# Expert FFN of a fused attention and mixture-of-experts kernel: transposed down products in 512-token f32r steps

### Which function is being tuned?

```python
def attn(x):                       # x: layernormed, b x 1024 x 128; 16 heads of 64, chunks of 64 tokens
    q, k, v = silu(x @ Wq.T), silu(x @ Wk.T), x @ Wv.T
    lr, wd = sigmoid(x @ Wlr.T) * BASE_LR, sigmoid(x @ Wbeta.T) * BASE_WD   # means over each chunk
    def step((W_in, W_out), chunk):
        p_q = softmax(einsum('bnhd,bDhd->bnhD', qi, W_in), axis=1)          # over the chunk's tokens
        o = einsum('bnhD,bDhd->bnhd', p_q, W_out)
        p = softmax(einsum('bnhd,bDhd->bnhD', ki, W_in), axis=1)
        grad_out = einsum('bnhD,bnhd->bDhd', -p, vi)
        a = einsum('bDhd,bnhd->bnhD', W_out, vi)
        g_z = -(p * a - p * sum(p * a, -1, keepdims=True))
        grad_in = einsum('bnhd,bnhD->bDhd', ki, g_z)
        return (wi * W_in - li * grad_in, wo * W_out - lo * grad_out), o
    return scan(step, (W_in_init, W_out_init), chunks) @ Wo.T

def ffn(x):                        # 8 experts, hidden 512, dense; the gate is zero for experts not kept
    probs = softmax(x @ Wr + br)
    gate = probs * keep            # keep: the most probable expert and those with cumulative probability below 0.8
    h = relu(einsum('bth,ehf->betf', x, W1) + b1)
    y = einsum('betf,efh->beth', h, W2) + b2
    return einsum('bte,beth->bth', gate, y)

xn = layernorm(x)                  # x: 8 x 1024 x 128, f32
out = x + attn(xn) + ffn(xn)
```

### What does the change do?

The experts' outputs are now computed transposed (output features on the partitions, 512 tokens in the columns). `up` makes one 128-row block for 512 tokens. ScalarE applies bias and relu twice to the same bank, once into f32 and once into an f32r tile, the high part; GpSimd subtracts the two for the low part. `down` is three f32r products into `b_exp`, accumulated over the four blocks of an expert; VectorE adds the second bias and multiplies by the gate in one operation, with the gate of an expert broadcast over all partitions by a DMA through a DRAM tensor, and GpSimd sums the experts in `ffnT`. At slot 58 and after the last unit `ffnT` is transposed back on TensorE and added to `res`. The second weights are split in high and low parts like the first; only four experts are held at a time, and the other four are loaded, split and written over them from slot 27 on. The experts start at slot 6, with one up a slot and two in eight slots. The work that makes the second group's normalized input, rates and gates stands in earlier slots.

```diff
-        w1_s = [sb("w1_hi", [P, E, F], F32R), sb("w1_lo", [P, E, F], F32R)]
-        w2_s = sb("w2_s", [P, E, FT, D])
+        w1_s = [sb("w1_hi", [P, HELD, F], F32R), sb("w1_lo", [P, HELD, F], F32R)]
+        w2_s = [sb("w2_hi", [P, HELD, FT * D], F32R), sb("w2_lo", [P, HELD, FT * D], F32R)]
         wo_s = sb("wo_s", [P, PAIRS, D])
-        b2_s = sb("b2_s", [P, D])
+        b2_s = sb("b2_s", [D, E])
...
-        gate = sb("gate", [P, TILES, E])
-        gateT = sb("gateT", [P, L])
+        gate = sb("gate", [P, GT, E])
+        gateT = sb("gateT", [E, L])
...
-        hbuf = sb("hbuf", [P, 2, FT, TOK])
+        LAG = 3
+        h_full = sb("h_full", [P, LAG, GTOK])
+        h_s = [sb("h_hi", [P, LAG, GTOK], F32R), sb("h_lo", [P, LAG, GTOK], F32R)]
+        GATE_RING = 3
+        gate_cols = sb("gate_cols", [P, GATE_RING, GTOK])
+        gated = sb("gated", [P, GTOK])
+        ffnT = sb("ffnT", [P, GROUPS, GTOK])
+        gate_rows = nc.dram_tensor("gate_rows", (GROUPS, E, GTOK), F32).ap()
...
-        SPLIT += [(w1[e], [t[:, e] for t in w1_s]) for e in range(E)]
+        SPLIT += [(w, [t[:, e % HELD] for t in parts]) for e in range(E)
+                  for w, parts in ((w1[e], w1_s), (w2[e].rearrange("(t f) d -> f t d", f=P), w2_s))]
         QKV_SPLITS = 6
+        HELD_FREE_SLOT = 27
...
-        FFN_SLOT = 3
+        FFN_SLOT = 6
+        DOUBLE_SLOTS = 18, 20, 28, 34, 42, 44, 52, 54
         PROJ_SLOT = 3
-        UPS = STEPS * E * 2
+        BLOCKS = E // HELD
+        UPS = GROUPS * E * FT
         FULL = (STEPS - 1) * STEP_UNITS + PROJ_SLOT
-        EXTRA = 1
         SLOTS = UNITS + 2
 
         def ups_by(slot):
 
-            left = UPS - (UNITS - FFN_SLOT)
-            return min(max(slot - FFN_SLOT, 0) + max(left - EXTRA * max(UNITS - slot, 0), 0), UPS)
+            return min(max(slot - FFN_SLOT, 0) + sum(n < slot for n in DOUBLE_SLOTS), UPS)
 
         def ups_at(slot):
             return range(ups_by(slot), ups_by(slot + 1))
 
-        def ys_at(slot):
-
-            return [i - 2 for i in ups_at(slot) if i >= 2] + ([UPS - 2, UPS - 1] if slot == UNITS else [])
+        def downs_at(slot):
+
+            first_done = next(n for n in range(SLOTS) if ups_by(n) == UPS)
+            return [i - LAG for i in ups_at(slot) if i >= LAG] + (list(range(UPS - LAG, UPS)) if slot == first_done else [])
+
+        def experts_at(slot):
+
+            return [i // FT for i in downs_at(slot) if i % FT == FT - 1]
+
+        def slot_of_up(i):
+            return next(n for n in range(SLOTS) if i in ups_at(n))
+
+        def ffn_of(i):
+
+            block, g, e, ft = i // (GROUPS * HELD * FT), i // (HELD * FT) % GROUPS, i // FT % HELD, i % FT
+            return g, block * HELD + e, ft
...
+        def splits_at(slot):
+
+            n = slot - 1
+            if 0 <= n < 2 * HELD:
+                return [QKV_SPLITS + n]
+            m, kind = divmod(slot - HELD_FREE_SLOT, FT)
+            if 0 <= m < HELD and kind < 2:
+                return [QKV_SPLITS + 2 * (HELD + m) + kind]
+            return []
...
-        T_SLOT, LOGITS_SLOT, ROUTE_SLOT = 17, 19, 25
-        SPREAD_SLOT = (1, 26)
-        EXP_SLOT = (1, 26)
-        GATE_T_SLOT = (7, 34)
-
-        LN_AT = {(10, 3): 0, (11, 1): 1, (11, 2): 2, (12, 1): 3, (14, 1): 4, (14, 2): 5, (15, 1): 6, (15, 2): 7, (16, 1): 8}
-        RATE_AT = {(20, 3): 0, (21, 1): 1, (21, 2): 2}
-        GATES_AT = ({(1, 1): 0, (1, 2): 1, (2, 1): 2, (2, 2): 3, (2, 3): 4, (3, 1): 5, (5, 1): 9, (5, 2): 10, (5, 3): 11,
-                     (6, 0): 12},
-                    {(26, 1): 0, (26, 2): 1, (27, 1): 2, (27, 2): 3, (28, 1): 4, (28, 3): 5, (30, 3): 9, (31, 1): 10,
-                     (31, 2): 11, (31, 3): 12})
-
-        GUESS_SLOT = 12
-        POOL_GATES_SLOT, POOL_GATE_LINKS = (4, 29), (6, 7, 8)
-
-        SIDE_READ_BY = [(rates_ready, 1), (rates_ready, 1), (tanh_lr_ready, 2), (rates_ready, 2)]
+        T_SLOT, LOGITS_SLOT, ROUTE_SLOT = 10, 12, 13
+        SPREAD_SLOT = (1, 18)
+        EXP_SLOT = (1, 14)
+        GATE_T_SLOT = (9, 25)
+
+        LN_AT = {(4, 3): 0, (5, 1): 1, (5, 2): 2, (6, 1): 3, (8, 1): 4, (8, 2): 5, (9, 1): 6, (9, 2): 7, (10, 1): 8}
+        RATE_AT = {(13, 1): 0, (13, 2): 1, (13, 3): 2}
+        GATES_AT = ({(1, 1): 0, (1, 2): 1, (2, 1): 2, (2, 2): 3, (2, 3): 4, (3, 1): 5, (7, 1): 9, (7, 2): 10, (7, 3): 11,
+                     (8, 0): 12},
+                    {(14, 1): 0, (14, 2): 1, (15, 1): 2, (15, 2): 3, (15, 3): 4, (16, 1): 5, (20, 1): 9, (20, 2): 10,
+                     (20, 3): 11, (21, 1): 12})
+
+        GUESS_SLOT = 7
+        POOL_GATES_AT = {4: (0, 6), 5: (0, 7), 6: (0, 8), 17: (1, 6), 18: (1, 7), 19: (1, 8)}
+        FFN_ADD_SLOT = (58, UNITS)
...
-            eng.wait_ge(zeros_set, 1)
-            for dst, src in ((w2_s[:], w2.rearrange("e (t f) d -> f e t d", f=P)), (b2_s[0:E], b2)):
-                eng.dma_start(dst, src).then_inc(out_load, 16)
+            eng.dma_start(b2_s[:], b2.rearrange("e d -> d e"), allow_slow_non_contiguous=True).then_inc(b2_load, 16)
             load_x(1)
-            for n in range(LANDED + RING, len(SPLIT)):
+            HELD_SPLITS = QKV_SPLITS + 2 * HELD
+            for n in range(LANDED + RING, HELD_SPLITS):
                 load_weights(n)
 
+            def store_gate_rows(g):
+                eng.wait_ge(gateT_ready, g + 1)
+                eng.dma_start(gate_rows[g], gateT[0:E, g * GTOK:(g + 1) * GTOK]).then_inc(gate_rows_stored, 16)
+                eng.wait_ge(gate_rows_stored, 16 * (g + 1))
+
+            def load_gate_cols(q):
+                g, e = expert_of(q)
+                if q >= GATE_RING:
+                    eng.wait_ge(y_used, q - GATE_RING + 1)
+                eng.dma_start(gate_cols[:, q % GATE_RING], gate_rows[g, e:e + 1].broadcast_to([P, GTOK]))\
+                    .then_inc(gate_cols_load[q % GATE_RING], 16)
+
+            store_gate_rows(0)
+            for q in range(GATE_RING):
+                load_gate_cols(q)
+            for n in range(HELD_SPLITS, HELD_SPLITS + RING):
+                load_weights(n)
+            load_gate_cols(GATE_RING)
+            store_gate_rows(1)
+            for q in range(GATE_RING + 1, GROUPS * E):
+                load_gate_cols(q)
+                m = q - GATE_RING - HELD + 1
+                if 0 < m < HELD:
+                    for kind in range(2):
+                        load_weights(HELD_SPLITS + 2 * m + kind)
...
+            def sum_expert(q):
+                g, e = expert_of(q)
+                if e == 0:
+                    return
+                eng.wait_ge(y_used, q + 1)
+                eng.tensor_tensor(ffnT[:, g], ffnT[:, g], gated[:], ALU.add).then_inc(ffnT_ready, 1)
+
+            def lo_h(i):
+
+                eng.wait_ge(h_ready, i + 1)
+                if i >= LAG:
+                    eng.wait_ge(down_mm, i - LAG + 1)
+                eng.tensor_tensor(h_s[1][:, i % LAG], h_full[:, i % LAG], h_s[0][:, i % LAG].bitcast(F32), ALU.subtract)\
+                    .then_inc(h_lo_ready, 1)
...
+                for i in ups_at(slot - 1):
+                    lo_h(i)
+                for q in experts_at(slot - 1):
+                    sum_expert(q)
+                if slot in POOL_GATES_AT:
+                    gates(*POOL_GATES_AT[slot])
                 if slot == 0:
                     split_lo(QKV_SPLITS - 1)
-                if 1 <= slot <= E:
-                    split_lo(QKV_SPLITS + slot - 1)
+                for n in splits_at(slot):
+                    split_lo(n)
...
-                _, e, half = ffn_of(i)
+                _, e, ft = ffn_of(i)
                 eng.wait_ge(up_mm, i + 1)
 
-                if i // 2 >= 2:
-                    eng.wait_ge(y_mm, 2 * (i // 2) - 2)
-                for n in range(2):
-                    ft = 2 * half + n
-                    op = eng.activation(hbuf[:, e % 2, ft], up_bank(i)[:, n * TOK:(n + 1) * TOK], ACT.Relu,
-                                        bias=b1_s[:, e * FT + ft:e * FT + ft + 1])
+                if i >= LAG:
+                    eng.wait_ge(h_lo_ready, i - LAG + 1)
+                if i >= LAG:
+                    eng.wait_ge(down_mm, i - LAG + 1)
+                for dst in (h_full[:, i % LAG], h_s[0][:, i % LAG]):
+                    op = eng.activation(dst, up_bank(i)[:], ACT.Relu, bias=b1_s[:, e * FT + ft:e * FT + ft + 1])
                 op.then_inc(h_ready, 1)
...
-                step, e, half = ffn_of(i)
-                if step == 0 and half == 0:
-                    eng.wait_ge(lo_rest_ready, QKV_SPLITS - VECTOR_SPLITS + e + 1)
+                g, e, ft = ffn_of(i)
+                if g == 0 and ft == 0:
+                    eng.wait_ge(lo_rest_ready, QKV_SPLITS - VECTOR_SPLITS + 2 * e + 1)
+                if i == GT * FT:
+                    eng.wait_ge(xnT_ready, 3)
...
-                for n in range(2):
-                    f0 = (2 * half + n) * P
```

(178 more changed lines are left out.)

13 lines of the change are left out of this document (6 added, 7 removed).

### Where does the old version spend its time?

How to read it: one execution, slowest core, us unless ns; L and a number is a source line. 1 busy time by engine, 2 the same in 40 slices (tenths; PEclk the granted TensorE clock), 3 DMA queues, 4 the chain that set the end, 5 groups by cost and what they waited for, 6 DMA issues and landing times.

```text
span 277.4 us, 11150 instructions; the slowest of 8 cores (273.3 to 277.4 us)
## 1 busy us (share of the span) xinstructions
PE 264.7 (95%) x4192; PEld 242.6 (87%) x4192; DVE 180.2 (65%) x786; ACT 198.9 (72%) x862; POOL 101.1 (36%) x153
## 2 busy tenths in 40 slices
PE   8879588999999999999999999999999999999996
PEld 6648587899999989999989989999999999999995
DVE  2434778658867868666678657677767677667522
ACT  1467887878867788767877768677777777777761
POOL 2433559553422323232254223323333234224210
PEclk9997999999999999999999999999999999999999
DMA  6999202200000000000000000000000000000000
GB/s 131 210 247 293 66 2 78 78 4 4 4 2 2 5 2 19 2 6 1 5 2 4 0 4 16 8 4 2 4 2 4 2 2 24 4 2 2 4 2 20
DMA packets 6837, 8.82 MB, mean 32 GB/s; under 512 B 1528, under 2 KB 3776, under 8 KB 6784
## 3 DMA queue, kind: packets, MB, share of 16 engines
q1 hardware_dynamic: 5280, 6.82, 9.2%
q10 hardware_dynamic: 1504, 1.29, 1.9%
HBM read 7.59 MB, written 0.52 MB: 29 GB/s over the span
## 4 chain that ended last, share of the span: by engine, by line
PE 86%; DMA 6%; ACT 4%; DVE 1%; issue 1%; ACTq 1%; SPq 0%; DVEq 0%
PE b_exp L607 21%; PE b_up L607 15%; PE b_zm L607 14%; PE b_proj L607 11%; PE b_y L607 8%; PE b_ag L607 7%; PE b_ag L824 5%; DMA states<-in_state_pack 4%; PE b_ag L828 2%; PE b_ag L825 2%; DMA qkT<-in_wkT 2%; ACT ez L529 2%; DVE qkT L989 0%; PE b_exp L653 0%; ACT tanh_s L502 0%
## 5 line engine op out<-in xcount | busy, mean ns | idle before, releaser
L529 ACT ACTIVATE ez<-b_zm,nmax 128x64 f32<-128x64 f32 x256 | 78.6, 318 | 46.5 <-DVE nmax L1037 46.3
L431 POOL TENSOR_TENSOR pz<-ez,erec 128x256 f32<-128x256 f32 x64 | 39.6, 619 | 121.7 <-DVE erec L1082 121.5
L607 PE MATMUL b_exp<-w_s,hbuf 128*128 128x128 f32 x504 | 66.9, 275 | 0.2 <-issue 0.2
L607 PEld LDWEIGHTS b_exp<-w_s,hbuf 128*128 128x128 f32 x504 | 61.6, 191 | 0.8 <-issue 0.6
L529 ACT ACTIVATION_READ_ACCUMULATOR ez<-b_zm,nmax 128x1 f32 x256 | 53.2, 208 | 0.0
L1037 DVE TENSOR_REDUCE nmax<-b_zm 128x4 f32<-128x256 f32 x64 | 27.2, 424 | 39.4 <-PE b_zm L607 39.1
L523 ACT ACTIVATE hbuf<-b_up,front_s 128x256 f32<-128x256 f32 x112 | 48.9, 512 | 0.7 <-PE b_up L607 0.7
L422 POOL TENSOR_TENSOR states<-states,rates 128x256 f32<-128x256 f32 x60 | 37.5, 625 | 28.3 <-PE b_ag L607 24.9
L1052 DVE TENSOR_TENSOR kv<-b_ag,rates 128x256 f32<-128x256 f32 x60 | 25.5, 424 | 19.0 <-PE b_ag L825 15.6
L607 PE MATMUL b_up<-xnT_hi,w_hi 128*128 128x256 f32 x112 | 32.4, 289 | 0.0
L607 PE MATMUL b_zm<-wo_s,states 64*64 64x128 f32 x512 | 28.7, 294 | 3.7 <-DVE qkT L989 2.8
(11 more groups left out here) (153 smaller groups left out, 619.7 us busy)
## 6 DMA issues: line engine op xcount, KB each, us to landing
raw_ring<-in_w SPq DMA_DIRECT2D x6, 256.0 KB, 2.6
res<-in_x SPq DMA_DIRECT2D x2, 256.0 KB, 4.5
qkT<-in_wqT SPq DMA_DIRECT2D x2, 256.0 KB, 5.0
qkT<-in_wkT SPq DMA_DIRECT2D x2, 256.0 KB, 7.1
qkT<-in_wvT SPq DMA_DIRECT2D x2, 256.0 KB, 7.7
wo_s<-in_woT ACTq DMA_DIRECT2D x1, 512.0 KB, 10.8
qkT<-in_w SPq DMA_DIRECT2D x2, 256.0 KB, 6.6
out<-res SPq DMA_DIRECT2D x8, 64.0 KB, 1.6
```

Source lines behind the costliest of these rows:

```text
L431: eng.tensor_tensor(pz[:, r // QUADS % 2, r % QUADS], ez[:, r % 2], erec[:, r % 2].unsqueeze(2).broadcast_to([P, 4, CHUNK]), ALU.mult).the ...
L529: return eng.activation(ez[:, r % 2, n], z_ps[:, n % 2, n // 2], ACT.Exp, bias=nmax[:, r % 2, n:n + 1], accum_out=esum[:, r % 2, n:n + 1])
L607: return eng.matmul(o, a, b, start=start, stop=stop, **kw)
```

### How long did it take before?

| | before |
|---|---|
| time, median of 3 (lowest to highest) | 277.34 us (276.25 to 279.02) |
| the profiled execution's own time | 279.21 us |
| its span, slowest core (all cores) | 277.4 us (273.3 to 277.4) |
| TensorE matmul busy | 264.7 us, 95% |
| ScalarE busy | 198.9 us, 72% |
| VectorE busy | 180.2 us, 65% |
| GpSimd busy | 101.1 us, 36% |
| chain that ended last | PE 86%, DMA 6%, ACT 4%, DVE 1% |

### What did the forecast say?

TensorE was the limit before; after the change TensorE (near 3.56 us a unit) and ScalarE (about 3.5) were both nearly full. Some 58 units at about 3.75 us, about 1 us given back: likeliest 265 us, range 255 to 275; no full sum written.

### Did it help?

Change in run time: +4.7%.

| | changed kernel |
|---|---|
| time, median (lowest to highest) | 290.45 us (289.59 to 293.27) |
| the kernel before, on the same chip | 278.16 us |
| ratio to the kernel before | 1.0469, 95% interval 1.0373 to 1.0565 |
| span of the profiled execution, slowest core | 288.2 us |

What follows compares the result with a forecast made beforehand.

Steps and rivals of the forecast that it cites:

- That TensorE loses 21 us: Whole kernel: cheaper ups, downs and no bias products, less eight added transposes, take 21 us off TensorE, floor near 256 us.
- That ScalarE comes to about 3.5 us a unit: ScalarE over 50 to 250 us: 2.94 us a unit, plus 0.45 for wider relus and 0.1 for weight splits.
- That 58 units then take about 3.75 us each: Some 58 units: both engines nearly full and work uneven, so about 3.75 us each, roughly half of the saving lost.
- 1 us back: End of the kernel: the closing transposes and adds give back about 1 us.
- That slots 3 to 5 lose their filler: Early slots 3 to 5: they lose their filler; no size was given.
- That the low part is only one more operation on an engine a third busy: GpSimd, each unit: the low part of h is one more operation, engine about a third busy; no length given.
- The strongest way to the other side: In-order relus delay next exponentials, low parts precede downs: units stay 4 us, 281 us; slower by over 1% given 0.07.

### Why was the prediction wrong?

265 us had been forecast, and the kernel took 290.45 us against 278.16 us before.

**What made the kernel slower.** The recurrence is worked in 64 slots, and the experts' work, 64 units of an up and a down (1.38 us of TensorE's time each), is filler in them. The main cause is the eight slots that now hold two such units, the double slots. They cost 14.4 us more than the same slots before, 12.3 of it in slots 18, 20, 28, 34, 42 and 44 (33.9 us against 21.7). Of those 12.3 us, 8.3 are TensorE's work of the six second units. Another 5.1 us are its waits: the second up needs the bank that two relus (0.58 us to the start of the next, 0.68 for the last) still read, those relus stand behind the exponentials and copies of the unit, and the next unit's scores stand behind the second up. What an ordinary slot saves, 0.2 us, comes off. With one of the two relus left out the waits fell to 1.4 us, the six slots to 30.5 us and the kernel to 283.4 us.

The places that the work came from gave little back. From slot 3 to slot 8 TensorE had three ups and four downs less than before, an estimated 6 us by their 0.71 and 0.98 us in the trace of the kernel before, and the slots ended 2.1 us earlier. From slot 61 to the end it had five ups and four downs less, and the stretch took 18.4 us in both kernels; with the low part left out, which the last down waits for, it took 15.9 us.

**What the place of a second unit costs.** With the low part of h left out in both, the kernel took 288.1 us with the double slots where the change has them and 280.95 us with all eight behind slot 50, where the second up has its own bank and the projections' work has ended. That pair shows what the double slots before 51 cost by their place, 7 us: a second unit costs 2.2 us there and 1.1 us behind. How much of it is the bank and how much ScalarE's lighter load behind slot 50 the pair doesn't separate. In the complete kernel the move showed the same up to slot 51, which began at 219.6 us, 14.6 us ahead of the changed kernel; but 8.3 us of that are TensorE's work put off, as 45 of the 64 units were done and not 51. The lead over the kernel before, 6.4 us, says little: 3.1 us of it are a shorter start, and that kernel had done 48 units.

**Why the move didn't help the complete kernel.** It took 301.8 us. The double slots right behind another took 7.2 to 8.9 us each, those with a single one ahead of them 4.4 to 5.1. With the low part left out besides, all eight took 4.2 to 4.6 us. So there it is GpSimd's subtraction, 1.29 us for each unit and made a slot late behind pz, that the down products wait for: 11.3 us of waits in the profile, with a mean granted clock of 0.89, against 1.00 without the low part. A second unit in a slot is dear in this form in two ways: through one bank and two relus in the middle, through the low part where double slots are dense.

**That TensorE loses 21 us.** Mis-sized. The 512-column f32r matmul was right (0.23 us). But ordinary slots got shorter by 0.17 to 0.21 us, and by 0.2 to 0.44 us with attention; over a period of eight slots that is 30.7 to 28.9 us, 0.23 us a slot, 14.5 us for 64 units. A down was booked at 0.96 us and the new one at 3 x 0.23 = 0.69. To the start of the next product it went from 0.98 to 0.78 us, since 0.09 us of either is the change to that product: 13 us for 64 downs where 17 had been forecast.

**That ScalarE comes to about 3.5 us a unit.** Right: 171.8 us of work in the stretch from 50 to 250 us, about 47 units, is 3.6 us each. The pair of relus takes 1.27 us where 1.33 had been forecast. The Trainium skill's page "ScalarE: Activation LUTs" (What ACT_TABLE_LOAD costs) gives 280 ns plus 0.833 ns an element for an ACTIVATE with a pointer bias, 707 ns for 512 elements; the trace has 697.

**That 58 units then take about 3.75 us each.** This is the step that failed. It took the mean load of each engine, added something for the imbalance, and gave the double slots and the emptied slots no price. Measured are 4.13 us a unit from slot 8 to slot 63 (227.2 us for 55; 3.86 before), though ordinary slots are as short as 3.2 to 3.5 us. In place of an even 3.75 us the runs showed TensorE's pace in ordinary slots and 5.35 to 6.4 us in the double ones before 51. The mean load told little: with the f32 relu and the low part left out, which took 31.5 us from ScalarE and 77 us from GpSimd, the kernel still took 280.0 us, because TensorE sets the pace of ordinary slots in either case. What counts is which operations stand in one round in the slots that aren't ordinary, and the list of double slots was in the diff to be priced one by one. The 5.35 us of slot 42 are 0.42 us of max, 2.0 of exponentials and copies, 1.3 of relus, 0.9 of the second up and 0.7 of scores up to the next max. The prediction's terms don't add up to its forecast either: 58 x 0.17 = 9.9 us off 277.3 and 1 us back is 268 us, so 3 us of the 265 have no term.

**That slots 3 to 5 lose their filler.** It was named and then given no price. TensorE had three ups and one down less there, an estimated 3.1 us by the same lengths, and the three slots ended 1.2 us earlier (11.8 to 10.6 us).

**That the low part is only one more operation on an engine a third busy.** It was given no length. It is 1.29 us, 82 us in all, and GpSimd is 71% busy. In the changed kernel it costs 2.3 us (288.1 us without it), mostly at the end, where the last down waits 1.4 us for it. The Trainium skill's "GPSIMD Engine Reference" (3.1 Elementwise — side-by-side cycle accounting) has 4497 ns for a two-input add of 2048 f32 elements and 2.6 cycles an element, at 1.2 GHz; an estimate for 512 from it is 1.17 us. The trace has 1.29, and 0.61 for 256, so 2.6 ns an element; the measurement decides.

**What wasn't foreseen at all.** In slot 10 TensorE waits 2.6 us for the normalized tokens of the second group, whose preparation the 512-token steps pull forward by seven slots, and then runs at a lower clock; the slot takes 4.4 us more than before. With the layernorm one slot earlier the wait went and slots 3 to 9 grew by 3.0 us, as the same VectorE then held up the softmax, so early slots had little room for that work. In slot 27 the first down behind the second group's first expert waits, through VectorE, for the DMA that broadcasts the gate: the slot takes 4.6 us where it takes 3.5 on cores without the wait, and 5.6 us in the kernel without the f32 relu and the low part.

**The strongest way to the other side.** It had the kernel slower, by relus that delay the next exponentials and by low parts before the down products, at 4 us a unit. The direction and both ingredients were those measured, but in some slots, not in all; the delay came through the bank and the second up, and 281 us was too low.

What stays open: no run without something left out was faster than the kernel before, and the best with parts left out, 280.0 and 280.95 us, are still 0.6% over it. A kernel with the double slots apart from one another behind slot 50, a fourth buffer for the relus and slot 10 mended was not run, so whether the complete form can be faster stays open. How the rest of TensorE's saving divides between the empty first slots and the small work of the second group in slots 9 to 16 was read from the slots and not tried alone.

### What carries over to other kernels?

When filler is redistributed over the slots of a recurrence, price the fullest and the emptiest slots, not the mean: work taken out of a slot that its own chain limits gives little back, and a second filler unit in a slot goes through its buffers in turn. Before two products are put in one slot, follow the bank: who reads it, behind what that reader stands in its in-order engine, and what waits behind the second product. An operation on an engine with room still needs its length and its place: with a lag counted in units, denser slots shorten it, and a helper that was a slot ahead becomes one that is waited for.

### What did the runs show of the hardware?

- A 512-column f32r matmul with 128 x 128 weights starts every 0.23 us, a 256-column one every 0.12 us: at these lengths f32r costs by the column, and the wider step saved only about 4%.
- After TensorE's 2.6 us wait in slot 10 the down products started 0.42 us apart instead of 0.23, and the granted clock from 60 to 68 us was 0.79 of 2.4 GHz in the mean; part of that stretch ran at 1.2 GHz. The mean clock of the cores was 0.972 to 0.990 in the changed kernel and 0.988 to 1.000 before. The Trainium skill's "TensorE: Matmul & The Clock Gate" (What's actually happening) ties the clock to how busy the array has been; the rows agree, as it fell behind a wait and rose again when the matmuls followed without a gap. A wait of TensorE can thus cost more than its length: slot 10 took 7.7 us on this core, and 6.4 us on cores 1 and 3, which had the same 2.6 us wait but a granted clock of 1.00 in it. With the wait gone it took 3.75 us.
- GpSimd's subtraction of two 512-element rows takes 1.29 us, where VectorE's work on 512 elements with an operand in PSUM takes 0.68 to 0.74 us.
